# Splitting the shared-expert products and moving them within a feed-forward block

## What was changed

Of `shared_up(1)`, `(4)` and `(5)` and of both `shared_down`, the two halves are placed apart in TensorE's list. The first half of `shared_down(0)` stands ahead of the slot product; the up half of `shared_up(4)` stands behind `rows_in(0)`; the up half of `shared_up(5)` and the second half of `shared_down(1)` stand behind `hidden`. On VectorE, `shared_hidden` 0, 1 and 2 stand one step earlier each, 4 stands behind `take_rows(0)`, and 5 behind `take_hidden(0)`. On ScalarE the first silu stands ahead of the exponential. The gate product waits for each transposed half (c) on its own. Transfers keep their order and their waits.

```diff
--- before.py
+++ after.py
@@ -527,9 +527,6 @@
                 act.copy(logits[:, 4 * half:4 * half + 4, 0:E],
                          logits_banks[half][:, 0:4 * E].rearrange("p (t e) -> p t e", e=E))\
                    .then_inc(logits_sb, 1)
-            act.wait_ge(shifted_ready, 1)
-            act.activation(probs[:, :, :], probs[:, :, :], ACT.Exp).then_inc(expl_ready, 1)
-
             def shared_silu(k):
                 act.wait_ge(sh_up_psum, k + 1)
                 if k >= 2:
@@ -538,7 +535,10 @@
                 act.activation(sh_silu[0:rows, k % 2, :], sh_up_banks[k][0][0:rows, :], ACT.Silu)\
                    .then_inc(sh_silu_ready, 1)
 
-            for k in range(5):
+            shared_silu(0)
+            act.wait_ge(shifted_ready, 1)
+            act.activation(probs[:, :, :], probs[:, :, :], ACT.Exp).then_inc(expl_ready, 1)
+            for k in range(1, 5):
                 shared_silu(k)
                 if k == 2:
                     act.wait_ge(probs_ready, 1)
@@ -612,21 +612,21 @@
                     vec.match_replace(left[r % 2], best, source, 0.0).then_inc(left_ready, 1)
                     vec.wait_ge(left_ready, r + 1)
 
+            shared_hidden(0)
             vec.wait_ge(order_psum, 1)
             first_eight(0)
             vec.wait_ge(expl_ready, 1)
             vec.tensor_reduce(esum[:, :], probs[:, :, :], AX_X, ALU.add).then_inc(esum_ready, 1)
-            shared_hidden(0)
             vec.wait_ge(esum_ready, 1)
             vec.reciprocal(rsum[:, :], esum[:, :]).then_inc(rsum_ready, 1)
+            shared_hidden(1)
             first_eight(1)
             vec.wait_ge(rsum_ready, 1)
             vec.tensor_tensor(probs[:, :, :], probs[:, :, :], rsum[:, :].unsqueeze(2).to_broadcast([P, NT, E]),
                               ALU.mult).then_inc(probs_ready, 1)
-            shared_hidden(1)
             first_eight(2)
+            shared_hidden(2)
             first_eight(3)
-            shared_hidden(2)
             vec.wait_ge(slots_psum, 1)
             vec.tensor_scalar(token[:, :], slots_bank[:, 0:NC], -1.0, float(T), ALU.mult, ALU.add)\
                .then_inc(token_ready, 1)
@@ -639,7 +639,6 @@
             vec.wait_ge(place_ready, 1)
             vec.tensor_copy(weight_index[:, :], weight_place[:, :]).then_inc(weight_index_ready, 1)
             shared_hidden(3)
-            shared_hidden(4)
 
             def take_rows(n):
                 vec.wait_ge(xgT_psum, n + 1)
@@ -672,17 +671,18 @@
             if first:
                 vec.wait_ge(consts_ready, 3)
             take_rows(0)
+            shared_hidden(4)
             for n in range(NC):
                 if n > 0:
                     select_tokens(n - 1)
                 multiply(n)
                 if n < NC - 1:
                     take_rows(n + 1)
-                if n == 0:
-                    shared_hidden(5)
                 if n > 0:
                     low(n - 1)
                 take_hidden(n)
+                if n == 0:
+                    shared_hidden(5)
             select_tokens(NC - 1)
             low(NC - 1)
 
@@ -703,12 +703,13 @@
             def shared_up(k, which=(0, 1)):
                 half, part = k // 3, k % 3
                 cols = slice(part * P, part * P + SH[part])
-                if k == 4:
-                    pe.wait_ge(token_ready, 1)
-                    pe.wait_ge(logits_sb, 2)
-                elif k >= 2:
-                    pe.wait_ge(sh_hT_ready, k if k == 5 else k - 1)
+                if k in (2, 3) and which[0] == 0:
+                    pe.wait_ge(sh_hT_ready, k - 1)
                 for i in which:
+                    if k == 4 and i == 0:
+                        pe.wait_ge(token_ready, 1)
+                    if k == 5:
+                        pe.wait_ge(*((sh_silu_ready, 5), (sh_hT_ready, 5))[i])
                     weights, to = (m.sh_gate, m.sh_up)[i], sh_up_banks[k][i]
                     for c in range(KC):
                         ins = pe.matmul(to[0:SH[part], :], weights[:, c, cols],
@@ -716,23 +717,24 @@
                 if which[-1] == 1:
                     ins.then_inc(sh_up_psum, 1)
 
-            def shared_down(half):
+            def shared_down(half, tiles=range(4)):
                 pe.wait_ge(sh_hT_ready, 3 * half + 3)
-                for t in range(4):
+                for t in tiles:
                     for part in range(3):
                         ins = pe.matmul(sums(4 * half + t), sh_hT[0:SH[part], part, t * P:t * P + P],
                                         m.sh_down[0:SH[part], part, :], start=(part == 0 and t % 2 == 0), stop=False,
                                         skip_group_check=True)
-                ins.then_inc(sh_y_psum, 1)
+                if tiles[-1] == 3:
+                    ins.then_inc(sh_y_psum, 1)
 
             if first:
                 pe.wait_ge(consts_ready, 1)
             for half in range(2):
                 turn_normed(pe, m, s, half)
-                pe.wait_ge(s.xnT_act, 2 * half + 2)
                 if first and half == 0:
                     pe.wait_ge(small_loaded, 16 * 5)
                 for c in range(KC):
+                    pe.wait_ge(s.xnT_act, 2 * half + c + 1)
                     ins = pe.matmul(bank[half][0:E, :], m.gate[:, c, :], m.xnT[:, c, half * 512:half * 512 + 512],
                                     start=(c == 0), stop=(c == KC - 1))
                 ins.then_inc(turned_logits_psum, 1)
@@ -745,20 +747,23 @@
                                        m.ident[0:E, 0:E])
                 ins.then_inc(logits_psum, 1)
             shared_up(0, (1,))
+            shared_up(1, (0,))
             pe.wait_ge(order_ready, 1)
             for t in range(NT):
                 ins = pe.transpose(order_banks[:, t * P:t * P + P], ranked[:, t, 0:E], m.ident[:, :])
             ins.then_inc(order_psum, 1)
-            shared_up(1)
+            shared_up(1, (1,))
             shared_up(2)
             shared_up(3)
+            shared_down(0, (0, 1))
+            pe.wait_ge(logits_sb, 2)
             pe.wait_ge(first_ready, CAP // 8)
             for e in range(EC):
                 ins = pe.matmul(slots_bank[e * CAP:(e + 1) * CAP, 0:NC], chosen_first[:, :],
                                 m.ident[0:E, e * NC:(e + 1) * NC], start=True, stop=True)
             ins.then_inc(slots_psum, 1)
-            shared_down(0)
-            shared_up(4)
+            shared_down(0, (2, 3))
+            shared_up(4, (0,))
 
             def rows_in(n):
                 pe.wait_ge(gathered[n % AHEAD], 16 * (n // AHEAD + 1))
@@ -817,17 +822,22 @@
                     ins.then_inc(combined, 1)
 
             rows_in(0)
+            shared_up(4, (1,))
             for n in range(NC):
                 up(n)
                 if n < NC - 1:
                     rows_in(n + 1)
                 if n == 0:
-                    shared_up(5)
+                    shared_up(5, (0,))
                 if n == 1:
-                    shared_down(1)
+                    shared_down(1, (0, 1))
                 if n >= 2:
                     combine(n - 2, range(0, 4))
                 hidden(n)
+                if n == 0:
+                    shared_up(5, (1,))
+                if n == 1:
+                    shared_down(1, (2, 3))
                 if n >= 2:
                     combine(n - 2, range(4, 8))
                 down(n)
```

## The program it belongs to

```python
logits = x @ gate_w.T                          # [1024, 64]
scores = softmax(logits); topk_w, topk_i = top_k(scores, 6)
# the first 32 tokens of each expert keep their place
g = einsum('ech,ehi->eci', buf, w_gate)        # 64 experts, 32 slots, 256 -> 176
u = einsum('ech,ehi->eci', buf, w_up)
y = einsum('eci,eih->ech', silu(g) * u, w_down)
shared = silu(h @ sw_gate) * (h @ sw_up) @ sw_down   # 256 -> 352 -> 256
return combined(y, topk_w) + shared

x = x + 0.5 * ffn(layernorm(x))
x = x + attention(layernorm(x))
x = x + 0.5 * ffn(layernorm(x))
```

## Baseline

| | before |
|---|---|
| median of 3 runs | 477.27 us (476.0 to 477.66) |
| profiled execution, its time | 478.8 us |
| profiled execution, its span | 476.8 us |
| TensorE (PE) busy | 421.7 us, 88% |
| VectorE (DVE) busy | 291.9 us, 61% |
| ScalarE (ACT) busy | 224.3 us, 47% |
| GpSimd (POOL) busy | 135.8 us, 28% |

### Profiler output for the unedited kernel

The page is one execution under the profiler, slowest core; times in us unless marked ns, Lnnn a source line. Parts: engine busy times, 40 slices in busy tenths (PEclk is TensorE's granted clock), DMA queues, the critical chain, the costliest instruction groups (busy, mean ns, idle before and its releaser), DMA issues.

```text
span 476.8 us, 9911 instructions
## 1 busy us (share of the span) xinstructions
PE 421.7 (88%) x3424; PEld 261.9 (55%) x3424; DVE 291.9 (61%) x1129; ACT 224.3 (47%) x599; POOL 135.8 (28%) x354
## 2 busy tenths in 40 slices
PE   3889589999997986989999899998979889999996
PEld 1335255566664544566666666666633546656655
DVE  6193124344347778899999999996749123444444
ACT  6330011111114757899999999997652011111110
POOL 2001333344300034354453444520000531443400
PEclk9999789999998996899999999999999989999999
DMA  8999357999979001986006000004021647999952
GB/s 261 368 385 377 132 204 268 391 345 335 335 197 129 0 1 64 366 300 90 3 1 88 4 2 2 1 3 154 30 89 34 213 153 245 342 351 340 350 177 88
DMA packets 27636, 86.01 MB, mean 180 GB/s; under 512 B 6723, under 2 KB 16580, under 8 KB 23492
## 3 DMA queue, kind: packets, MB, share of 16 engines
q1 hardware_dynamic: 20288, 78.03, 50.0%
q0 software_dynamic: 2560, 4.21, 3.0%
q10 hardware_dynamic: 4740, 3.15, 2.1%
HBM read 80.92 MB, written 4.46 MB: 179 GB/s over the span
## 4 chain that ended last, share of the span: by engine, by line
PE 57%; DVE 18%; ACT 15%; DMA 7%; issue 2%; DVEq 0%; POOLq 0%; ACTq 0%
PE bank L812 12%; PE bank L781 10%; DMA rows<-xn 5%; ACT scratch L988 5%; DVE scratch L1078 4%; ACT scratch L986 4%; PE bank L798 4%; PE bank L801 4%; PE bank L723 4%; PE bank L714 3%; DVE scratch L1076 3%; PE bank L1187 3%; PE bank L770 3%; PE bank L289 2%; PE bank L1175 2%; ACT at_probsT L978 2%
## 5 line engine op out<-in xcount | busy, mean ns | idle before, releaser
L1175 PE MATMUL bank<-ident,scratch 128*128 128x128 f32 x384 | 67.7, 288 | 16.4 <-ACT at_probsT L978 12.4
L485 POOL DMA_INDIRECT ff_xg<-rows,ff_gather_index x32 | 32.1, 1004 | 166.1 <-PE bank L770 80.0
L812 PE MATMUL bank<-ff_y,ff_select 128*128 128x256 f32 x512 | 75.1, 291 | 0.0
L558 ACT ACTIVATE ff_y<-bank,ff_slot_weight 128x256 fp32r<-128x256 f32 x32 | 15.2, 474 | 115.0 <-PE bank L801 115.0
L812 PEld LDWEIGHTS bank<-ff_y,ff_select 128*128 128x128 f32 x512 | 64.6, 190 | 2.3 <-issue 1.1
L988 ACT ACTIVATE scratch<-scratch,at_neg_max 128x256 f32<-128x256 f32 x128 | 63.4, 496 | 0.0
L1175 PEld LDWEIGHTS bank<-ident,scratch 128*128 128x128 f32 x384 | 40.6, 143 | 38.2 <-ACT scratch L988 16.9
L1078 DVE CUSTOM_DVE_ANT_0 scratch<-bank,spare,at_neg_offset 128x256 f32<-128x256 f32 x128 | 61.2, 478 | 0.1
L664 DVE TENSOR_TENSOR ff_h<-bank,ff_gsilu 128x176 f32<-128x176 f32 x32 | 10.9, 341 | 71.2 <-ACT ff_gsilu L550 71.2
L986 ACT ACTIVATE scratch<-scratch,at_neg_max 128x128 f32<-128x128 f32 x128 | 50.3, 393 | 7.5 <-DVE at_neg_max L1078 4.3
L1076 DVE CUSTOM_DVE_ANT_0 scratch<-bank,spare,at_neg_offset 128x128 f32<-128x128 f32 x128 | 44.2, 346 | 11.2 <-PE bank L1164 11.2
(11 more groups left out here) (142 smaller groups left out, 683.2 us busy)
## 6 DMA issues: line engine op xcount, KB each, us to landing
w_gu<-in_w_gu SPq DMA_DIRECT2D x24, 1408.0 KB, 13.1
w_lo<-in_w_lo SPq DMA_DIRECT2D x24, 512.0 KB, 13.5
spare<-in_w_gu SPq DMA_DIRECT2D x4, 1408.0 KB, 11.5
scratch<-in_w_gu SPq DMA_DIRECT2D x4, 1408.0 KB, 10.6
w_hi<-in_w_hi SPq DMA_DIRECT2D x24, 192.0 KB, 15.4
spare<-bias_rows_dram SPq DMA_DIRECT2D x32, 128.0 KB, 5.2
spare<-in_w_lo SPq DMA_DIRECT2D x4, 512.0 KB, 12.5
rows<-xn ACTq DMA_DIRECT2D x2, 1024.0 KB, 15.0
```

Of the source, the lines that this page charges most:

```text
L812: ins = pe.matmul(sums(t), select[:, n % 2, t * P:t * P + P], y[:, n % 2, part, :], start=False, stop=(n == NC - 1), skip_group_check=True)
L1175: ins = pe.transpose(probs_banks[a][:, j * P:j * P + P], work[:, (2 * p + a) % 8, j * P:j * P + P], m.ident[:, :])
```

## Measured

Change in run time: -0.8%.

The changed kernel takes 473.34 us in the median of 18 runs (471.64 to 477.36); the kernel before, run beside it, takes 477.48 us (474.23 to 479.64). The ratio is 0.992, with a 95% interval of 0.9897 to 0.9943: 4.1 us faster. In a later series of six runs the changed kernel had a ratio of 0.9895 (0.9857 to 0.9932). One execution of each kernel was profiled; that of the kernel before was 1.3 us slower than its median.

The account below looks back on a forecast made before the run. Each feed-forward block was taken as bound by VectorE's routing chain, then the first row gather. Terms 1.3 - 1.1 + 0.5 + 3.0 + 1.0 gave 4.7 us, less 1 us for clock: 3.7 us, 473.6 us, range 471.6 to 476.0.

Parts of the forecast that it names:

- The waits before down(0) and down(1) go, 2.0 us in each block: Both blocks: shared_up(5) covers the 1.52 us wait before down(0); splitting shared_down(1) removes another 0.5 us.
- I keep back 1 us for a lower granted clock, since TensorE idles longer before the rows: After the longer idling before the gathered rows: 1 us taken off the best-case gain of 4.7 us.
- This part of the change is worth 4.0 us: Both blocks, removed waits only: 3.0 us before down(0) and 1.0 us from splitting shared_down(1).
- The slot product comes 1.7 us late: Second block: a shared_down half ahead waits for shared_hidden(2), so the slot product starts near 369.7 and delays the gather.
- TensorE took the rows no later in the changed kernel: Second block: despite late slots, TensorE takes the rows at about 376.5; before, it did shared work until 377.46.
- The gate product starts on the first half, 0.45 us each time: Gate product, no longer waiting 1.05 us for both transposed halves: saves once in first block, twice in second, 1.3 us.
- The half of shared_up(4) behind the rows costs 1.1 us in the first block and is about even in the second (1.7 against 1.52 us): After the gathered rows: the 1.7 us half fills only 0.6 us in the first block, a 1.52 us wait in the second.
- The terms for gate, slots and shared_up(4) sum to a gain of 0.7 us: Both blocks: 1.3 us gate gain, 1.1 us first-block loss, 0.5 us second-block gain with late slots counted.

## Looking back

### Why the prediction was right in its total and wrong in its sum

The prediction was 473.6 us, and 473.34 was measured. The main cause is this: splitting the last shared products around `hidden`, with `shared_hidden(5)` behind `take_hidden(0)`, gave the whole gain. Alone it took the kernel from 478.42 to 471.2 us (ratio 0.9853, 0.9804 to 0.9902); everything else in the change, alone, made it 0.34% slower (478.44 against 477.12 us, interval 0.07% to 0.61%).

- *The waits before down(0) and down(1) go, 2.0 us in each block.* Right: both, 1.52 and 0.52 us, are gone from the trace, and with only this part made they were gone too.
- *I keep back 1 us for a lower granted clock, since TensorE idles longer before the rows.* This is the step that failed, in its sign. TensorE did idle longer: 7.65 us instead of 4.20 in the first block, 2.81 us instead of none in the second. But in the first block the products behind the rows lost about 2.3 us to the low clock, against 2.0 us before the change (their durations less those at the full clock), and in the second block they ran at 1.00. What the step left out is a fall that the change takes away. In the kernel before, the 1.52 us wait before `down(0)` was followed in both blocks by a stretch at 0.50 (at 388 us 0.50, 1.00 after the change), in which `up(1)` took 2.17 us instead of 1.41. With three useless products in that wait and no other edit, that stretch was gone; from the first row transposes to the `up` of chunk 2 it took 18.8 us instead of 20.5 in the second block and 19.7 instead of 21.6 in the first, and the kernel went from 478.42 to 475.77 us. So the clock gave 1.6 to 1.9 us in each block of that trace.
- *This part of the change is worth 4.0 us.* Too small. With only this part made, the same stretch was 3.1 us shorter in the first block and 3.8 us in the second, 6.9 us in all, and the kernel 7.2 us faster (about 4.7 to 9.4 us by the interval). The two figures do not prove each other: in that trace 0.8 us of the 3.1 us was left at the first block's end, and attention, which no edit touched, was 2.0 us shorter than before.
- *Which wait brings a fall.* This stays open. In the kernel with all but this part the same 1.52 us wait came back in both blocks, and the clock stayed at 1.00 behind it. The Trainium skill describes in "TensorE: Matmul & The Clock Gate", section "HAM oscillation — how this bites in real kernels", a kernel that waits 3 to 5 us for a transfer between its bursts of products and starts the next burst at the lower clock. The traces here have 0.50 behind shorter waits too, of 1.52, 1.90 and 3.11 us, but not behind every one of the first two lengths. Nor did the clock rise over the whole kernel: the mean granted clock went from 0.971 to 0.965 in the profiled executions, with the loss mostly in attention and in the wait for the first block's rows.
- *The slot product comes 1.7 us late.* Right in kind: 26.1 instead of 24.8 us behind the gate product, 1.4 us. The prediction left out that the new 1.90 us wait ahead of it can bring a low clock of its own; in the second block it did in two of the four traces with half of `shared_down(0)` ahead of the slot product, and then the slots were 3.0 us late. As forecast, TensorE took the rows no later in the changed kernel: 33.7 us behind the gate product, 34.2 before.
- *The gate product starts on the first half, 0.45 us each time.* Right: its waits went from 1.05 to 0.56 us.
- *The half of shared_up(4) behind the rows costs 1.1 us in the first block and is about even in the second (1.7 against 1.52 us).* Half right. Putting it back ahead of the rows took 0.6 us off the first block and 1.1 us off the second, where it fits into the 2.8 us wait for the rows; so the second block was not even.
- *The terms for gate, slots and shared_up(4) sum to a gain of 0.7 us.* Wrong: without the last part they cost 0.34% (478.44 against 477.12 us). What is over fits the lower mean clock (0.969 against 0.975 in the median of the executions), and one low stretch, at 366 us, is in that kernel's one trace; how often it comes in its other executions is not shown.

So the total came out by luck: a gain that was sized too small (4.0 for about 7) stood beside terms that cost instead of gaining. That the rest of the change still costs when the last part is there is likely from the two ratios (0.9853 for the part alone, 0.992 and 0.9895 for the whole), but their intervals overlap.

### What to carry to other kernels

A wait of 1.5 to 3 us on TensorE costs more than its length when the clock falls behind it, here 1.6 to 1.9 us on top of 1.52 us: look at the granted clock of the stretch after each wait, and price a removed wait with the durations on both sides of it. Split a block of ready work so that a piece of it covers each short wait for another engine's copy. Whether a small product on which a gather hangs has to come first is not settled here: putting it first left TensorE with nothing to do ahead of it, and gained nothing. When parts of a change are priced one by one, time the parts alone as well: here one of them had all of the gain. Compare the granted clock of the stages that were not touched before reading a gain from one trace.

### What was not expected of the hardware

Work that nobody needs made the kernel faster: 2.9 us of added products (1.46 us in each block), ratio 0.9944. Taking the slots 1.6 us earlier gained nothing, since TensorE then stood still for 3.11 us and ran the next 6 us at a granted clock of 0.50 to 0.65. The same 1.52 us wait was followed by 0.50 in one kernel and by 1.00 in another. And attention, with the same code in every kernel, took 196.9 to 197.5 us where its mean granted clock was 0.95, and 194.4 to 196.4 us where it was 0.97.
